# Image embedding by folded weights, text lookup moved into the MLPs, time-mix sums on TensorE, longer loop bodies

**Profiler page.** How to read it: one execution, slowest core, us unless ns; L and a number is a source line. 1 busy time by engine, 2 the same in 40 slices (tenths; PEclk the granted TensorE clock), 3 DMA queues, 4 the chain that set the end, 5 groups by cost and what they waited for, 6 DMA issues and landing times. The chain is left out here.

```text
span 6460.3 us, 177249 instructions
## 1 busy us (share of the span) xinstructions
PE 5833.1 (90%) x63915; PEld 3605.8 (56%) x63915; DVE 3739.4 (58%) x7638; ACT 3307.1 (51%) x6394; POOL 3046.9 (47%) x3240
## 2 busy tenths in 40 slices
PE   7699999999898999999989866665999999999999
PEld 2366666666335666666653322222666666666666
DVE  3477777777226777777752499995444444444443
ACT  5455545545674544444557666664444444444443
POOL 6533333333002333333320277775666666666666
PEclk8799999999999999999999888887999999999999
DMA  3200000000000000000000000002555555555554
GB/s 40 30 1 2 1 1 1 1 1 1 2 0 10 1 2 2 2 2 2 1 2 0 2 1 1 0 1 54 125 115 121 115 122 122 121 120 116 120 123 105
DMA packets 54932, 256.62 MB, mean 40 GB/s; under 512 B 13330, under 2 KB 18290, under 8 KB 27824
## 3 DMA queue, kind: packets, MB, share of 16 engines
q1 hardware_dynamic: 47856, 240.80, 16.3%
q0 software_dynamic: 6336, 5.69, 1.2%
HBM read 229.94 MB, written 16.50 MB: 38 GB/s over the span
## 5 line engine op out<-in xcount | busy, mean ns | idle before, releaser
L504 POOL TENSOR_TENSOR scores<-scores,rmax 128x392 f32<-128x392 f32 x768 | 648.8, 845 | 1708.9 <-DVE rmax L777 1708.9
L1747 POOL TENSOR_TENSOR moe_hs<-moe_h,moe_spread 128x512 f32<-128x512 f32 x816 | 1021.1, 1274 | 517.1 <-PE moe_phid L1460 348.9
L669 ACT ACTIVATE pt<-pt_ps 98x512 f32<-98x512 f32 x1024 | 610.4, 596 | 1084.7 <-PE pt_ps L583 1081.8
L1558 ACT ACTIVATE moe_hidden<-moe_phid 128x512 f32<-128x512 f32 x1020 | 580.6, 597 | 973.5 <-PE moe_phid L1460 973.5
L1663 DVE TENSOR_SCALAR moe_hidden<-moe_phid 128x512 f32<-128x512 f32 x612 | 422.8, 691 | 1049.9 <-PE moe_phid L1460 1035.3
L1472 PEld LDWEIGHTS moe_pout<-moe_w,moe_hidden 128*64 128x64 f32 x26112 | 799.0, 138 | 248.8 <-ACT moe_hidden L1558 203.3
L1460 PE MATMUL moe_phid<-moe_hs,moe_w 64*128 64x512 f32 x3264 | 828.9, 627 | 42.4 <-issue 38.8
L772 DVE TENSOR_TENSOR scores<-pscore,score_bias 128x392 f32<-128x392 f32 x1024 | 577.0, 564 | 481.5 <-PE pscore L568 473.3
L1472 PE MATMUL moe_pout<-moe_w,moe_hidden 128*64 128x64 f32 x26112 | 853.9, 224 | 0.0
L596 PEld LDWEIGHTS po<-va,pt 98*64 98x64 f32 x16384 | 567.1, 139 | 189.3 <-issue 188.9
L596 PE MATMUL po<-va,pt 98*64 98x18 f32 x16384 | 669.3, 215 | 0.2
(11 more groups left out here) (218 smaller groups left out, 9294.4 us busy)
## 6 DMA issues: line engine op xcount, KB each, us to landing
moe_spread<-moe_rows SPq DMA_DIRECT2D x408, 512.0 KB, 6.6
fused_out<-moe_dev SPq DMA_DIRECT2D x102, 126.0 KB
moe_rows<-moe_wtt SPq DMA_DIRECT2D x51, 64.0 KB, 3.1
txt_rows<-in_tables,txt_ids POOLq DMA_INDIRECT x198, 3.3
patches<-in_patches SPq DMA_DIRECT2D x16, 196.0 KB, 3.3
score_bias<-in_amask SPq DMA_DIRECT2D x2, 784.0 KB
moe_hidden<-in_w SPq DMA_DIRECT2D x1, 1024.0 KB, 4.8
moe_hidden<-in_b SPq DMA_DIRECT2D x1, 1024.0 KB, 6.9
```

The costliest lines, as they stand in the source:

```text
L504: nc.gpsimd.tensor_tensor(scores[:, w % 4, :, :], scores[:, w % 4, :, :], rmax[:, w % 4, :].unsqueeze(2).broadcast_to([P, NH, WIN]), ALU.s ...
L669: nc.scalar.activation(pt[:, v % 2, :, :].rearrange("p g q -> p (g q)"), pt_ps[0:2 * WIN, :], ACT.Exp).then_inc(pt_out, 1)
L1558: nc.scalar.activation(hidden[:, e % 4, b, :], phid[:, e % 2, b, 0:N], ACT.Relu).then_inc(hidden_act, 1)
L1747: nc.gpsimd.tensor_tensor(hs[:, e % 4, :], h1[:, q4 % 2, :], spread[:, e // SET % 2, e % SET, :], ALU.mult).then_inc(hs_out, 1)
```

**Timings so far.**

| what | value |
|---|---|
| time, median of 3 runs | 6470.04 us (6467.92 to 6478.76) |
| the profiled execution | 6462.14 us, span 6460.3 us |
| PE, DVE, ACT, POOL busy | 90%, 58%, 51%, 47% of the span |
| granted TensorE clock, mean | 0.944 of full speed |
| DMA | 256.62 MB, mean 40 GB/s |

**Task.**

```python
h = conv(x, pe_w, stride 4) + pe_b            # 16 images, 56x56 patches, 64 channels
t = layernorm(h.tokens(), pe_ng, pe_nb)
for i, shift in enumerate((0, 3)):
    t = swin_block(t, ...)                    # window attention, then MLP
txt = sum(tables[n][ngram_id_n(x_txt)] for n in 18 sizes) / 19      # 77 tokens a sequence
h = concatenate([t, txt], axis=1)             # 3136 + 77 tokens
# time mix, on the normalized h
k, v, r = h @ Wk.T, h @ Wv.T, h @ Wr.T
def step((p, q, o), (kt, vt)):
    no = max(o, u + kt); a = exp(o - no); b = exp(u + kt - no)
    y = (a * p + b * vt) / (a * q + b)
    ...
h = h + (sigmoid(r) * layernorm(y, ln_w, ln_b)) @ Wo.T
h = h + experts(layernorm(h))                 # 16 experts, best 2, layernorm
```

**Modification.** The centering matrix is multiplied into the patch weights once, at the start of the embedding, so that the convolution gives centered values; its bias goes into the square and into the normalization. The gain and shift of the embedding move from ACT to DVE, and its loop handles two pairs a turn (4 turns for 8). The text gathers move to GpSimd's list in the two MLPs, and the sums and the placing of their rows follow each MLP as a small stage. In the time mix the two additions of the denominator and the numerator become matmuls with the identity that accumulate in PSUM; gain and shift of the normalized y move from DVE to ACT; one bank serves both variances, one the gate and the output; and three engines list their pieces in another order. The attention loop makes 2 turns of 3 pairs, the experts' loop 4 turns of 12 chunks.

```diff
 def embed_images(kit):
+            nc.tensor.matmul(pw[0:32, 0:P], wt[:, :], kit.center[:, :], start=True, stop=True).then_inc(fold_mm, 1)
+            nc.tensor.matmul(pb[:, 0:1], kit.center[:, :], kit.col("pe_b"), start=True, stop=True).then_inc(fold_mm, 1)
             # PE, per strip: conv into one of four banks, then the variance
-                        nc.tensor.matmul(pcen[:, c % 4, 0:N], kit.center[:, :], conv[:, c % 2, :], ...)
             # ACT, per strip
-                        nc.scalar.activation(sq[:, s % 2, :], pcen[:, s % 4, 0:N], ACT.Square).then_inc(sq_out, 1)
+                        nc.scalar.activation(sq[:, s % 2, :], pconv[:, s % 4, 0:N], ACT.Square,
+                                             bias=bias[:, :]).then_inc(sq_out, 1)
-                        nc.scalar.activation(kit.stream[...], normed[...], ACT.Identity, bias=kit.col("pe_nb"), ...)
             # DVE, per strip
-                        nc.vector.tensor_scalar(conv[:, s % 2, :], pconv[:, 0:N], kit.col("pe_b"), None, ALU.add)
-                        nc.vector.tensor_tensor(normed[:, c % 2, :], pcen[:, c % 4, 0:N], rstd[:, c % 2, :], ALU.mult)
+                        nc.vector.scalar_tensor_tensor(out=normed[:, c % 2, :], in0=pconv[:, c % 4, 0:N], scalar=bias[:, :],
+                                                       in1=rstd[:, c % 2, :], op0=ALU.add, op1=ALU.mult)
+                        nc.vector.tensor_scalar(kit.stream[...], normed[...], kit.col("pe_ng"), kit.col("pe_nb"), ...)
...
+def mlp_and_text(kit, layer):
+    columns = (range(0, 6), range(6, TXT_COLS))[layer]
+    with kit.nc.sbuf_tensor(f"txt_rows{layer}", [TXT_P, len(columns), SIZES, C], F32) as rows:
+        mlp(kit, layer, rows, columns)
+        kit.clear()
+        place_text(kit, layer, rows, columns)
...
 def window_attention(kit, layer):
-            with eng.Fori(1, PAIRS - 1) as pair:
-                pair_of_batches(pair, False, False)
+            with eng.Fori(0, (PAIRS - 2) // 3) as t:
+                for k in (1, 2, 3):
+                    pair_of_batches(3 * t + k, False, False)
...
 def time_mix(kit):
             # PE
+            def sum_denom(p, c, ready, free):
+                ready(b1_out, c)
+                ready(da_out, c)
+                free(logden_out, c, 1)
+                nc.tensor.matmul(pden[:, 0:N], kit.ident[:, :], ex[:, c % 2, 3, :], start=True, stop=False)
+                nc.tensor.matmul(pden[:, 0:N], kit.ident[:, :], da[:, :], start=False, stop=True).then_inc(denom_mm, 1)
+            def sum_numer(p, c, ready, free):
+                ready(nb_out, c)
+                free(y_out, c, 1)
+                nc.tensor.matmul(pnum[:, 0:N], kit.ident[:, :], nb[:, :], start=True, stop=False)
+                ready(na_out, c)
+                nc.tensor.matmul(pnum[:, 0:N], kit.ident[:, :], na[:, :], start=False, stop=True).then_inc(numer_mm, 1)
-            steps(pe, (0, center), (3, center_y), (0, variance), (3, variance_y), (0, project), (4, output))
+            steps(pe, (0, center), (3, center_y), (0, variance), (2, sum_denom), (3, variance_y), (2, sum_numer), (4, output),
+                  (0, project))
             # ACT
+            def gain(p, c, ready, free):
+                ready(yn_out, c)
+                free(gated_out, c, 1)
+                nc.scalar.activation(ya[:, :], yn[:, :], ACT.Identity, bias=kit.col("ln_b"), scale=kit.col("ln_w"))
             steps(act, (0, square), (2, output_exponentials), (3, square_y), (0, deviation), (1, state_exponentials),
-                  (3, deviation_y), (2, reciprocal), (0, projected))
+                  (2, reciprocal), (3, deviation_y), (3, gain), (0, projected))
             # DVE
-            def denominator(p, c, ready, free):
-                nc.vector.tensor_tensor(denom[:, :], da[:, :], ex[:, c % 2, 3, :], ALU.add).then_inc(denom_out, 1)
             def quotient(p, c, ready, free):
-                nc.vector.tensor_tensor(numer[:, :], na[:, :], nb[:, :], ALU.add).then_inc(numer_out, 1)
-                nc.vector.tensor_tensor(y[:, c % 2, :], numer[:, :], recip[:, :], ALU.mult).then_inc(y_out, 1)
+                nc.vector.tensor_tensor(y[:, c % 2, :], pnum[:, 0:N], recip[:, :], ALU.mult).then_inc(y_out, 1)
-            def gain(p, c, ready, free):
-                nc.vector.tensor_scalar(ya[:, :], yn[:, :], kit.col("ln_w"), kit.col("ln_b"), ...)
-            steps(dve, (1, maxima), (2, states), (0, project), (2, denominator), (3, norm_y), (3, gain), (0, value), (2, quotient),
-                  (4, output))
+            steps(dve, (1, maxima), (2, states), (0, project), (3, norm_y), (4, output), (2, quotient), (0, value))
...
 def experts(kit):
-            with eng.Fori(0, (CHUNKS - 3) // 4) as t:
-                for k in (0, 1):
+            with eng.Fori(0, (CHUNKS - 3) // 12) as t:
+                for k in range(6):
```

More of the change, by code:

```diff
@@ L184, in embed, with embed_images @@
 def embed(kit):
+    hash_text(kit, kit.ids)
+    embed_images(kit)
+def embed_images(kit):
     nc = kit.nc
[L192 to L200, removed]
+    N, K = STRIP, STRIPS
+    HALF, S = K // 2, 2 * K
     with ExitStack() as ctx:
@@ L205, in embed_all @@
         sems = lambda names: [sem(n) for n in names.split()]
-        w = sb("pe_w", [32, P])
+        wt, w, bias = sb("pe_wt", [P, 32]), sb("pe_w", [32, P]), sb("pe_bias", [P, 1])
         patches = sb("patches", [32, 2, HALF * N])
[L208 to L214, removed]
-        patches_in = sems("patches_in0 patches_in1")
[L216 to L221, removed]
+        sq, logv, rstd, normed = (sb("pe_" + n, [P, 2, N]) for n in "sq logv rstd normed".split())
+        pconv, pvar = ps("pconv", 4, 512), ps("pvar", 2, 512)
+        pw, pb = ps("pw", 512), ps("pb", 512)
+        w_in, fold_mm, fold_out = sems("w_in fold_mm fold_out")
+        patches_in = sems("patches_in0 patches_in1")
+        conv_mm, var_mm, sq_out, logv_out, rstd_out, normed_out, stream_out = sems(
+            "conv_mm var_mm sq_out logv_out rstd_out normed_out stream_out")
         block = ctx.enter_context(nc.Block())
@@ L231, in _ @@
                                  ).then_inc(patches_in[h], 16)
[L233 to L239, removed]
         @block.tensor
         def _(pe):
-            open_all(pe, conv_mm, cen_mm, var_mm)
+            open_all(pe, conv_mm, var_mm)
@@ L244, in _ @@
             pe.wait_ge(w_in, 16)
-            with pe.Fori(0, PAIRS) as p:
-                for s in range(K + 2):
-                    if s < K:
+            nc.tensor.matmul(pw[0:32, 0:P], wt[:, :], kit.center[:, :], start=True, stop=True).then_inc(fold_mm, 1)
+            nc.tensor.matmul(pb[:, 0:1], kit.center[:, :], kit.col("pe_b"), start=True, stop=True).then_inc(fold_mm, 1)
+            pe.wait_ge(fold_out, 2)
+            with pe.Fori(0, PAIRS // 2) as t:
+                for s in range(S + 1):
+                    if s < S:
@@ L248, in _ @@
                         if s % HALF == 0:
-                            pe.wait_ge(patches_in[s // HALF], p * 16 + 16)
-                        pe.wait_ge(conv_out, at(p, K, s))
-                        nc.tensor.matmul(pconv[:, 0:N], w[:, :], patches[:, s // HALF, (s % HALF) * N:(s % HALF + 1) * N],
+                            pe.wait_ge(patches_in[s // HALF % 2], t * 32 + 16 * (s // K) + 16)
+                        pe.wait_ge(normed_out, at(t, S, s - 3))
+                        nc.tensor.matmul(pconv[:, s % 4, 0:N], w[:, :],
+                                         patches[:, s // HALF % 2, (s % HALF) * N:(s % HALF + 1) * N],
@@ L252, in _ @@
                                          start=True, stop=True).then_inc(conv_mm, 1)
                     c = s - 1
[L254 to L262, removed]
+                    if 0 <= c:
+                        pe.wait_ge(sq_out, at(t, S, c + 1))
+                        pe.wait_ge(logv_out, at(t, S, c - 1))
@@ L263, in _ @@
                         nc.tensor.matmul(pvar[:, c % 2, 0:N], kit.average[:, :], sq[:, c % 2, :],
                                          start=True, stop=True).then_inc(var_mm, 1)
[L265 to L268, removed]
+        @block.scalar
+        def _(act):
+            open_all(act, sq_out, logv_out, rstd_out)
+            act.preload_act_table_set(LN_EXP)
+            act.wait_ge(fold_out, 2)
+            with act.Fori(0, PAIRS // 2) as t:
+                for s in range(S + 2):
+                    if s < S:
+                        act.wait_ge(conv_mm, at(t, S, s + 1))
+                        act.wait_ge(var_mm, at(t, S, s - 1))
+                        nc.scalar.activation(sq[:, s % 2, :], pconv[:, s % 4, 0:N], ACT.Square,
+                                             bias=bias[:, :]).then_inc(sq_out, 1)
+                    c = s - 2
+                    if 0 <= c:
+                        act.wait_ge(var_mm, at(t, S, c + 1))
+                        act.wait_ge(rstd_out, at(t, S, c - 1))
```

(128 more changed lines are left out.)

39 lines of the change are left out of this document (14 added, 25 removed).

**After the run.** The kernel now needs 1.2% more time.

| kernel | median | range | ratio to before (95% interval) |
|---|---|---|---|
| before | 6470.04 us | 6467.92 to 6478.76 | 1 |
| changed | 6556.57 us | 6530.75 to 6557.10 | 1.0117 (1.0077 to 1.0157) |

The account below looks back on a forecast made before the run. Bounds were taken as ACT in the embedding and a cycle through TensorE's fixed order in the time mix. The terms -99 + 4 + 4 - 40 + 105 = -26 gave 6444 us; predicted 6440 us, between 6325 and 6545.

Parts of the forecast that it names:

- The mechanism of the time mix: Time mix: a longer cycle replaces DVE's 13.51 us period; 15.4 us a step, 56 x 1.9 = +105 us.
- the term of the eight matmuls: Time mix cycle: denominator, variance, numerator, output, keys and values on TensorE, about 0.8 us each warm, put at 7.5 us.
- The strongest way to end slower: Time mix: the sums stay at the low clock, the cycle reaches 17.3 us, +212 us, giving 6551 us; slower overall 0.29.
- the embedding with its folding: Embedding: ACT's three operations with waits take about 2.0 us a strip, 64 x 1.55 = -99 us; folding some 4 us.
- the loops: Experts and attentions: a turn costs perhaps 3.7 us of PE idleness; eight turns fewer in each, about -40 us.
- The text: Text tail, about 38 us, leaves the embedding and returns as two stages behind the MLPs, gathers hidden: about +4 us.

**Why the prediction was wrong.**

The forecast was 6440 us (6325 to 6545), from a sum of -26 us; the kernel became slower by 86.5 us, at 6556.57 us. The main cause is the time mix: its step rose from 13.71 to 16.97 us, and the stage from 804.5 to 990.2 us, which is +185.7 us where +105 were forecast. With the two additions put back on DVE the kernel took 6424.81 us and the step 14.68 us; with ACT's reciprocal also behind the deviation of y again, and DVE's list as it was, 6359.61 us and 13.63 us. So, taken back in this order, the sums on TensorE account for 2.29 us a step (128 us over 56 steps) and the order of the two lists together for another 1.05 us (59 us); this is all of it.

- **The mechanism of the time mix was right, its size was not.** The forecast saw that DVE's load of 13.5 us a step would be replaced by a closed cycle: maxima, da on GpSimd, eight matmuls in TensorE's fixed order, the copy of the values, the next maxima. It gave the cycle 7.2 + 7.5 + 0.7 = 15.4 us. The trace shows 7.47 + 8.97 + 0.55 = 16.99 us. The step that failed is the term of the eight matmuls: at 0.8 us each, 7.5 us leave 1.1 us for the slow clock, which is one or two slow matmuls. TensorE stands idle for 3.94 us, and then three matmuls are slow: they start 1.66, 1.53 and 1.53 us ahead of the next, and only then 0.86 and 0.77 us. The forecast went by one projection of the kernel before, which started at 4313.26 us, after a pause of 4.3 us, and took 1.62 us. The next rows of that trace show that it was not the only slow one; the starts are 1.41 and 1.53 us apart:

```profile
4314.67 1.74 PE L1032 MATMUL mix_pv<-mix_h,mix_w 128*128 128x459 f32 x2
...
4316.20 1.32 PE L1032 MATMUL mix_pr<-mix_h,mix_w 128*128 128x459 f32 x2
```

- **The clock on the cycle was shown to be the cause of that.** With four matmuls a step, whose results are overwritten, added ahead of the sums, the granted clock in the mix rose from 0.79 to 0.99, the step fell from 16.97 to 14.84 us and the kernel from 6556.57 to 6428.81 us, although TensorE had more to do. The Trainium skill, page "TensorE: Matmul & The Clock Gate", section "HAM oscillation — how this bites in real kernels", describes bursts of matmuls that each start slow again because TensorE has waited ahead of them; this trace agrees, with the 1.53 and 0.77 us above.
- **The strongest way to end slower was named, at 17.3 us a step and 6551 us.** This named the sums at the low clock, and the step came near it (16.97 us), so the range, which ended at 6545 us, left out a case that had been worked out. That the total came so near as well (6556.57 us) is luck: it was added up with -95 us for the embedding with its folding and -40 us for the loops, which came to -20 and -74 us.
- **The embedding was forecast at 2.0 us a strip, -99 us and some 4 us for folding; it gained 20 us.** The count of work was right, one matmul of three and a round trip gone. What failed was the assumption that the two remaining matmuls would not bound it. TensorE is busy all the time in the loop, at a granted clock of 0.50, with its matmuls 1.60 us apart: 3.07 us a strip against 3.32 before. The 3.55 us that the forecast took for before were too much, as they counted TensorE's work up to 245 us: the strips' last matmul ends at 236 us, and what follows from 241.8 us on turns the text. With the convolution contracted over 128 rows, 96 of them zeros, instead of 32, the clock was 1.00, the strip took 1.70 us and the kernel 6465.14 us, 91 us less. The matmul that the fold took out was one of 128 rows, and between 100 and 120 us the clock had been 0.74 with it and is 0.50 without it. The same page of the Trainium skill, section "Why this matters for your kernels", states that one matmul of 32 rows takes the same time as one of 128. At the low clock that is so here, with both kinds 1.60 us apart; by that alone the padding would have changed nothing. In this loop it did, because the clock differed, and the measurement decides.
- **The longer bodies gained 74 us, not 40.** The forecast read the price of a turn from TensorE's idle time, 3.7 us in one window of the experts, and put 16 turns at 40 us, 2.5 us each. The idle time did fall by 42.5 us. The forecast left out that TensorE is slow behind each pause: the same matmuls of the attentions and the experts were busy for 31.3 us less. With the short bodies put back the three stages lost 97.5 us, 56.8 of them idle and 40.7 in longer matmuls.
- **The text was right.** It was forecast to come back at about +4 us; it took 32.4 us from behind the embedding and added 35.2 us to the two MLPs.

The terms together: mix +185.7, embedding -20.2, text +2.8, loops -73.8, which is the +94.5 us of the spans. Against the forecast the mix was 81 us worse and the embedding 75 us, and the loops 34 us better. All three errors come in the main from the clock at which TensorE works: behind a pause in the mix and behind a loop's turn, and in the image loop although it was busy.

**What to carry to other kernels.**

Moving additions from a busy vector engine to TensorE can cost more than it saves when TensorE then sits on the loop that sets the step: follow the cycle through every engine's fixed order, and price the matmuls behind a pause at the clock that the trace shows behind a pause, over as many matmuls as the trace shows slow. The same holds for the turn of a loop: its price is the pause and the slow matmuls behind it. A TensorE that is busy all the time need not be at its fast clock, as the image loop shows; read the granted clock beside the busy share, and the distance between the starts of equal matmuls. When a fold takes matmuls out of a loop, look at which are left.

**What the runs showed of the hardware.**

The image loop was the surprise: two matmuls a strip without a gap between them, one contracting 32 rows and one 128, stayed at the lower clock for most of the loop. The timeline of the changed kernel shows them 1.60 us apart:

```profile
44.19 1.68 PE L245 MATMUL pvar<-pe_sq,average 128*128 128x392 f32 x2
...
45.79 1.67 PE L238 MATMUL pconv<-patches,pe_w 32*128 32x392 f32 x2
...
47.39 1.68 PE L245 MATMUL pvar<-pe_sq,average 128*128 128x392 f32 x2
```

With both at 128 rows the clock was at its upper level, and a whole strip took 1.70 us. Why few rows go with the low clock, no run shows. The column of the granted clock is not to be trusted at the start of an execution: it reads 1.00 from 0 to 60 us in the changed kernel, while the matmuls of 44 to 47 us stand as far apart as those at 140 us, where it reads 0.50. With the short loop bodies put back it reads 1.00 through the whole image loop, though a strip took 3.15 us and 20 us in the middle hold 26 matmul instructions, where the changed kernel holds 27 at 0.50:

```profile
100.00:120.00 20.00, 20.00 (x26) 6.25 (x26) 6.87 (x14) 10.44 (x20) 0.00 (x0) 1.00 0.07 20
```

And a turn of a hardware loop of this size cost 4.6 to 6.1 us of the stage: 2.7 to 3.6 us in which TensorE stood idle, and 2.0 to 2.5 us by which its matmuls took longer.
